# Block index innermost in the units of the first FFN weight and in the quantised x

## What was changed

The host lays `w_fc` out so that within a row of 1024 the index in the block comes first and the block number is innermost. The chip's views of a unit change to match: the reduction to block maxima steps over elements 128 bytes apart, and both multiplies run over (row half, index in block, block) with the scales broadcast over the middle. x still comes as it was, so its maxima are reduced as before; its first multiply reads it in steps of 32 elements and writes it with the block number innermost, and the second works in that order. The order of the summed dimension is thus permuted alike in both inputs of the first product.

```diff
-    def bc32(ap):
-        return ap.unsqueeze(2).broadcast_to([128, 32, 32])
+    def bkv(ap):
+        return ap.rearrange("p (b k) -> p k b", k=32)
+
+    def kb3(ap):
+        return ap.rearrange("p (k b) -> p k b", b=32)
+
+    def bc_kb(ap):
+        return ap.unsqueeze(1).broadcast_to([128, 32, 32])
+
+    def rkb(ap):
+        return ap.rearrange("p (r k b) -> p r k b", r=2, b=32)
+
+    def bc_rkb(ap):
+        return ap.rearrange("p (r b) -> p r b", r=2).unsqueeze(2) \
+            .broadcast_to([128, 2, 32, 32])
...
         if u >= 16:
-            red = st.rearrange("p (b k) -> p b k", k=32)
-            src, dsti, dst = red, blk3(wi), blk3(wqs(n))
-            scb = wsc.ap().unsqueeze(2).broadcast_to([128, 64, 32])
-            rsb = rs.unsqueeze(2).broadcast_to([128, 64, 32])
+            red = st.rearrange("p (r k b) -> p r b k", r=2, b=32)
+            src, dsti, dst = rkb(st), rkb(wi), rkb(wqs(n))
+            scb = bc_rkb(wsc.ap())
+            rsb = bc_rkb(rs)
...
-            e.tensor_reduce(wam.ap(), red, axis=AX.X, op=AluOpType.max,
+            e.tensor_reduce(wam.ap().rearrange("p (r b) -> p r b", r=2), red, axis=AX.X, op=AluOpType.max,
                             apply_absolute_value=True)
...
-        e.tensor_tensor(blk3(xi), blk3(xa_t.ap()), bc32(am32.ap()),
+        e.tensor_tensor(kb3(xi), bkv(xa_t.ap()), bc_kb(am32.ap()),
                         op=AluOpType.mult).then_inc(v_xfree, 1)
         e.drain()
-        e.tensor_tensor(blk3(xi_t.ap()), blk3(xi), bc32(sc32.ap()),
+        e.tensor_tensor(kb3(xi_t.ap()), kb3(xi), bc_kb(sc32.ap()),
                         op=AluOpType.mult).then_inc(v_xq, 1)
...
     wfcP = np.ascontiguousarray(
-        wfc.reshape(128, 16, 2048).transpose(1, 0, 2)).reshape(16 * 128, 2048)
+        wfc.reshape(128, 16, 2, 32, 32).transpose(1, 0, 2, 4, 3)).reshape(16 * 128, 2048)
```

## What the kernel has to compute

```python
def block_quant(v, m_bits, bk):            # m_bits = 3, bk = 32
    *lead, K = v.shape
    vb = v.reshape(*lead, K // bk, bk)
    amax = jnp.max(jnp.abs(vb), axis=-1, keepdims=True)
    e = jnp.floor(jnp.log2(jnp.maximum(amax, tiny)))
    scale = jnp.exp2(e - m_bits)
    q = jnp.round(vb / scale) * scale
    return q.reshape(v.shape)

def lowprec_linear(x, w, b, m_bits, bk):
    return jnp.einsum('bsk,nk->bsn', block_quant(x), block_quant(w)) + b

h = gelu(lowprec_linear(x, w_fc, b_fc))    # x 4096x1024 a core, w_fc 4096x1024
out = lowprec_linear(h, w_proj, b_proj)    # w_proj 1024x4096
x = x + attn_part(xn) * silu(out)
```

## Where the time went without the edit

| | |
|---|---|
| time, median of 3 runs | 1518.58 us (1490.27 to 1673.47) |
| profiled execution: span of its slowest core | 1493.7 us (cores 1481.8 to 1493.7) |
| TensorE matmul, busy | 1286.4 us (86%) |
| VectorE, busy | 1018.7 us (68%) |
| ScalarE, busy | 690.8 us (46%) |
| 60 to 340 us: TensorE and VectorE busy | 237.3 and 193.2 us |
| 340 to 490 us: the same | 75.5 and 115.7 us |
| 600 to 1440 us: the same | 822.6 and 587.5 us |

### One profiled run, no edit

One profiled execution on the slowest core, in us unless ns is written; L12 is line 12 of the kernel. 1 busy time (PEld: TensorE's weight loads), 2 busy tenths in 40 slices (PEclk: granted clock), 3 DMA queues, 4 the chain that ended last, 5 costly groups with the idle time before them and its releaser, 6 DMA issues.

```text
span 1493.7 us, 24798 instructions; the slowest of 8 cores (1481.8 to 1493.7 us)
## 1 busy us (share of the span) xinstructions
PE 1286.4 (86%) x8592; PEld 831.2 (56%) x8592; DVE 1018.7 (68%) x1418; ACT 690.8 (46%) x1308; POOL 52.6 (4%) x91
## 2 busy tenths in 40 slices
PE   2879888986443779999999999999999999999976
PEld 1445545553222467657667567576576675665732
DVE  6477768568587346776776766767767767667663
ACT  6445646433454356436345354364363453543600
POOL 3300101000000000000000000000000000000000
PEclk9989999998555889999999999999999999999988
DMA  8976755875674470121121121121211211211202
GB/s 200 210 198 185 195 167 168 162 212 189 225 272 144 146 257 15 36 79 63 45 93 44 57 86 53 62 84 36 81 59 48 92 44 57 86 52 49 72 23 83
DMA packets 49032, 165.21 MB, mean 111 GB/s; under 512 B 6413, under 2 KB 8526, under 8 KB 44814
## 3 DMA queue, kind: packets, MB, share of 16 engines
q1 hardware_dynamic: 37214, 136.11, 28.3%
q0 software_dynamic: 11696, 27.53, 8.8%
HBM read 132.94 MB, written 42.21 MB: 117 GB/s over the span
## 4 chain that ended last, share of the span: by engine, by line
PE 56%; DVE 13%; DVEq 9%; DMA 8%; ACT 6%; issue 5%; SPq 1%; POOL 0%; another core or an unknown queue 0%; ACTq 0%; POOLq 0%
PE psB L911 28%; PE psA L893 16%; DMA gow<-gwT 3%; PE psA L752 2%; PE psB L781 2%; ACT h_t L1474 2%; DMA hg_s<-Hg 2%; ACT ab_t L1485 1%; DVEq L1113 1%; DVE wq L1013 1%; PE psB L928 1%; DVEq L1194 1%; DVEq L1106 1%; DVE th_t L1104 1%; PE psA L781 1%
## 5 line engine op out<-in xcount | busy, mean ns | idle before, releaser
L893 PE MATMUL psA<-xqT_t,WfcT 128*128 128x256 bf16 x4096 | 460.9, 275 | 7.7 <-ACT xqT_t L1464 5.0
L893 PEld LDWEIGHTS psA<-xqT_t,WfcT 128*128 128x128 bf16 x4096 | 403.6, 99 | 67.1 <-issue 8.4
L911 PE MATMUL psB<-WpjT,hq_t 128*128 128x512 bf16 x1920 | 421.7, 379 | 0.0
L1474 ACT ACTIVATE h_t<-psA,bfc_t 128x256 f32<-128x256 f32 x512 | 215.0, 473 | 215.1 <-PE psA L893 207.3
L911 PEld LDWEIGHTS psB<-WpjT,hq_t 128*128 128x128 bf16 x1920 | 186.7, 98 | 216.7
L1061 DVE TENSOR_TENSOR acc_t<-acc_t,ab_t 128x512 bf16<-128x512 bf16 x224 | 95.3, 426 | 170.0 <-ACT ab_t L1485 155.5
L1083 DVE TENSOR_TENSOR hq_t<-h_t,rsb_t 128x2048 int16<-128x2048 f32 x64 | 146.5, 2289 | 63.0 <-PE psB L911 60.6
L1485 ACT ACTIVATE ab_t<-h_t 128x512 bf16<-128x512 f32 x256 | 160.3, 633 | 5.4 <-DVE acc_t L1061 5.4
L1490 ACT ACTIVATE xa_t<-xa_t,nmr_t,rstd_t 128x1024 f32<-128x1024 f32 x32 | 39.6, 1238 | 127.8 <-DMA xa_t<-x 127.8
L1464 ACT CAST xqT_t<-psA 128x512 bf16<-128x512 f32 x56 | 30.1, 589 | 122.2 <-PE psA L873 122.2
L1087 DVE TENSOR_TENSOR hq_t<-hq_t,scb_t 128x2048 bf16<-128x2048 int16 x64 | 78.4, 1225 | 6.3 <-issue 0.4
(11 more groups left out here) (148 smaller groups left out, 1338.6 us busy)
## 6 DMA issues: line engine op xcount, KB each, us to landing
xt<-x SPq DMA_DIRECT2D x32, 512.0 KB, 8.0
wst<-wfcP SPq DMA_DIRECT2D x16, 1024.0 KB, 10.3
wst<-wpjP SPq DMA_DIRECT2D x16, 1024.0 KB, 6.7
xa_t<-x SPq DMA_DIRECT2D x32, 512.0 KB, 3.5
x_t<-x SPq DMA_DIRECT2D x32, 512.0 KB, 3.6
out<-x_t SPq DMA_DIRECT2D x32, 512.0 KB, 2.6
wfc_s<-wq SPq DMA_DIRECT2D x16, 512.0 KB, 8.6
wpj_s<-wq SPq DMA_DIRECT2D x16, 512.0 KB, 5.8
```

The costliest lines, as they stand in the source:

```text
L893: last = e.matmul(psA.ap()[:, 512 * (q % 4) + TT * r: 512 * (q % 4) + TT * r + TT], WfcT.ap()[:, 1024 * t + 128 * s:1024 * t + 128 * s + 128],
L911: last = e.matmul(bankB(2 * a + nh), hq_t.ap()[:, TT * t + 128 * a:TT * t + 128 * a + 128], wp4[:, 8 * nh:8 * nh + 8, t, :], start=(t == 0 ...
L1474: last = e.activation(h_t.ap()[:, TT * t:TT * t + TT], psA.ap()[:, 512 * (q % 4) + TT * r: 512 * (q % 4) + TT * r + TT], AF.Gelu, bias=bfc ...
```

## A guess before measuring

VectorE's weight quantising was often on the chain until about 490 us, then TensorE set the time. Gains of 4.3, 2 and 1.1 us were summed to 7 us, from 1493 to 1486 us, range 1474 to 1515.

## Measured

Run time stayed within half a per cent, up by 0.3%.

The change made the kernel slower, by little: 1494.66 us (median of 14 runs) against 1490.59 us for the kernel before (14 runs). The ratio, the time of the new kernel over that of the kernel before, is 1.003, with a 95% interval from 1.0021 to 1.0039, so 3.1 to 5.8 us were lost. The ratios here compare undisturbed runs alone, since some runs of either kernel take over 100 us longer on one half of the chip.

The account below looks back on a forecast made before the run.

Parts of the forecast that it names:

- the second multiply falls to 1225 ns for the weight and to about 0.65 us for x: VectorE's int16 times bf16 scale multiply in quantising: first weight 2293 to 1225 ns, x from 1225 ns to about 0.65 us.
- The first multiplies and the weight's reduce read float32 already and stay at full length.: VectorE's quantising of weight and x: these instructions keep their length, as they read float32 already.
- the sum: The forecast's total gain: 4.3 us on the chain, 2 us beside it, 1.1 us for x, given as 7 us.
- about 6 us of the weight's 17.1 us lie on the path: Until about 490 us: 47% of the second multiply's 9 us of chain, 4.3 us, plus 2 us where layernorm and gating queue.
- of x only the two tiles ahead of the FFN count: Two tiles of x ahead of the second stage, where TensorE sets the time, gain 1.1 us; the other 30 nothing.
- VectorE's wait for TensorE: After about 490 us VectorE, done with x and the next chunks, waits 3.18 us for TensorE, hiding x's other tiles.
- this rival: 128 byte steps double the weight's reduce and x's first multiply: about 1501 us; no chance of its own was given.

## Looking back

### Why the forecast was wrong

The main cause of the measured outcome is that the change makes two VectorE instructions read float32 in steps of 128 bytes. The weight's reduce to block maxima went from 2282 to 3664 ns and the first multiply of x from 1225 to 1915 ns, 44.2 us more of VectorE, while the second multiplies gave back 34.1 us. With those two reads laid along memory (which takes the maxima and scales of other blocks, with the same amount of work) and everything else of the change kept, the time over that of the kernel before was 0.9959 (0.9937 to 0.998) instead of 1.003 (1.0021 to 1.0039).

- Forecast: the second multiply falls to 1225 ns for the weight and to about 0.65 us for x. Right: 1225 and 692 ns, 17.1 and 17.0 us in all. The 16-bit multiply of 2048 elements took 2293 ns with its scale broadcast over the innermost dimension and 1225 ns without. The Trainium skill's "VectorE: DVE Perf Modes", section "What auto-detection actually checks", states that the engine takes its mode 2×_1P, the faster one that is open to an operation with two sources, if every tensor is 16 bits wide with a step of one. The trace agrees, with these two times.
- Forecast: "The first multiplies and the weight's reduce read float32 already and stay at full length." This step failed, for the reduce (2282 to 3664 ns) and for the first multiply of x (1225 to 1915 ns): a cost of 44.2 us that the sum put at nothing. It held for the first multiply of the weight (2293 ns before, 2292 after), whose source is laid out in the order in which it is read. The type float32 doesn't settle the length here: the reduce of the same 2048 float32 elements took about 2283 ns with steps of 4 and 8 bytes and 3618 to 3849 ns with steps of 16 to 128.
- Forecast: about 6 us of the weight's 17.1 us lie on the path (4.3 seen in the chain of waits, 2 beside it). Close. With the weight's part alone and its maxima read along memory the kernel was 4.6 us faster (2.4 to 6.7), 0.27 of VectorE's saving, where the sum had 0.37.
- Forecast: of x only the two tiles ahead of the FFN count, for 1.1 us, and the other 30 end in VectorE's wait for TensorE. The second half nearly held: the stretch from the second product's first matmul to the last tile was 862.71 us before and 862.74 us after. But four tiles counted, not two, since TensorE turns tiles 2 and 3 between the first products of the first and the second token tile, and the chain of waits runs through both. And the first multiply weighs more there than the second, as it frees the one buffer that the next load goes into: in each pair of tiles it lies on the chain twice and the second multiply once, 2 x 0.69 less 0.53, or 0.85 us. The two stretches at the start of the FFN grew by 0.95 and 0.84 us, the second where single cores of one trace lie up to 4.0 us apart. Without the stepped reads they shrank by 0.46 and 1.16 us.
- Forecast: in sum 7 us faster. It became 3.1 to 5.8 us slower. By parts, and as an estimate, the weight's 5 us more of VectorE at 0.28 us of the kernel for each gives 1.4 us, and x gives the 1.8 us of those two stretches: 3.2 us, the lower end of what was measured. Some 1.3 us of the middle of the interval stay unassigned. The weight's part and the part for x, each run alone, came to 1.0011 (0.9993 to 1.0028) and 1.001 (0.9994 to 1.0026), each too small for its interval to leave out 1. The time stayed within 2% of the kernel before, as was held likely, but not for the reason given: the forecast gain was lost in the steps.
- The way in which it was said that the time could end on the other side: the steps double the reduce and the first multiply of x, 1501 us. The mechanism of this rival is the one that happened, with a smaller price: the steps added 61 and 56%, not 100%. It had a loss of 8 us (1501 from 1493). Its own working with the measured lengths gives 2 us, a third of the weight's 5 us and two tiles of x at 0.16 us. The measured 3.1 to 5.8 us are more, for one since x lost 1.8 us and not 0.3.

### What to carry to other kernels

Before a layout is changed so that one operation gets its fast form, list every operation that reads the same data and write down its innermost step in bytes: here two earlier reads of the same data cost 44.2 us of VectorE to win 34.1. A float32 instruction that gains nothing from a layout can still lose by it: the reduce went from 2282 to 3664 ns. And where a single buffer is reloaded, look for the instruction that frees it. Here it lay on the path for each of the first four tiles of x, the faster one for only two, so a trade that was nearly even in busy time (0.69 against 0.53 us a tile) cost 0.85 us for each two tiles.

### What the runs showed of the hardware

For this reduce the price of a step on VectorE is a cliff, not a slope. A reduce of 2048 float32 took 2285 ns with neighbours 4 bytes apart and 2281 with 8, but 3794 with 16, 3849 with 32, 3618 with 64 and 3664 to 3670 with 128. That is 0.65 to 0.76 ns more for each element, and the multiply of x with its source in steps of 128 bytes paid the same 0.67.

The Trainium skill's "Advanced Engine Details and Errata", section "SBUF Cachelines", states that SBUF has lines of 16 bytes, and that at least two accesses to a line are needed to hide the latency of the memory. The tiles of these instructions lie in SBUF. The runs agree with this: with 8 bytes (2281 ns) two neighbours still fall into one line, and with 16 (3794 ns) each has its own. They show where the cliff lies, between 8 and 16 bytes for float32; that the lines are its cause is not shown by them, and neither another type nor a step between the two was run.

Not tried was a kernel that keeps the fast second multiplies and computes right maxima and scales without the steps.
